# A decoder layer's second layer norm: scale by quarters on GpSimd instead of one VectorE chain

**Profile.** How to read it: one execution, slowest core, us unless ns; L and a number is a source line. 1 busy time by engine, 2 the same in 40 slices (tenths; PEclk the granted TensorE clock), 3 DMA queues, 4 the chain that set the end, 5 groups by cost and what they waited for, 6 DMA issues and landing times.

```text
span 170.8 us, 2952 instructions
## 1 busy us (share of the span) xinstructions
PE 135.8 (80%) x924; PEld 117.0 (69%) x924; DVE 111.5 (65%) x372; ACT 72.0 (42%) x198; POOL 77.4 (45%) x85
## 2 busy tenths in 40 slices
PE   7897999998899878999999998899999997000000
PEld 2685998896549635888889898799999997000000
DVE  0247889988595799745668658576656655061991
ACT  3455665630971859524333452254434331000063
POOL 8149100000800000477777777664777777740500
PEclk9999999999999999999999999999999999755555
DMA  4999999300000006011121111110011111448016
GB/s 130 323 365 389 391 338 417 140 4 0 0 0 6 0 0 265 10 48 35 28 66 50 37 50 42 41 35 20 31 42 50 46 45 46 131 174 232 15 49 197
DMA packets 11422, 18.31 MB, mean 107 GB/s; under 512 B 1666, under 2 KB 6660, under 8 KB 11152
## 3 DMA queue, kind: packets, MB, share of 16 engines
q1 hardware_dynamic: 9344, 14.69, 24.9%
q0 software_dynamic: 1920, 3.24, 6.5%
q10 hardware_dynamic: 144, 0.21, 0.5%
HBM read 12.73 MB, written 6.24 MB: 111 GB/s over the span
## 4 chain that ended last, share of the span: by engine, by line
PE 67%; DVE 15%; ACT 5%; issue 4%; DMA 4%; POOL 2%; ACTq 0%; SPq 0%; DVEq 0%; POOLq 0%
PE bank L701 15%; PE bank L685 9%; PE bank L687 9%; PE bank L686 9%; PE bank L436 3%; DMA x2g<-sum_d 3%; PE bank L466 3%; PE bank L475 3%; ACT x2g L830 2%; PE bank L494 2%; PE bank L428 2%; PE bank L444 2%; POOL sum_d L956 2%; PE bank L712 2%; DVE stats L1382 2%
## 5 line engine op out<-in xcount | busy, mean ns | idle before, releaser
L945 POOL DMA_INDIRECT xe<-x_d,gidx x30 | 30.8, 1025 | 32.3 <-DVE gidx L1343 23.4
L956 POOL DMA_INDIRECT sum_d<-x,idx x30 | 29.7, 989 | 12.1 <-issue 7.6
L701 PE MATMUL bank<-W,hT 128*128 128x128 f32 x248 | 30.9, 275 | 1.2 <-DVE hT L1192 0.7
L701 PEld LDWEIGHTS bank<-W,hT 128*128 128x128 f32 x248 | 29.8, 191 | 2.0 <-DVE hT L1192 1.0
L1192 DVE TENSOR_TENSOR hT<-bank,gel 128x512 f32<-128x512 f32 (+2 forms) x40 | 22.7, 570 | 12.4 <-PE bank L687 9.1
L865 ACT ACTIVATE gel<-bank 128x512 f32<-128x512 f32 (+2 forms) x40 | 19.9, 501 | 24.5 <-PE bank L687 23.5
L685 PE MATMUL bank<-xeTh,W1h 128*128 128x384 f32 (+1 forms) x48 | 15.9, 331 | 0.0
L936 POOL TENSOR_SCALAR x<-r,mv,rs 128x128 f32<-128x128 f32 x4 | 3.5, 890 | 26.0 <-DVE nmr L1075 26.0
L686 PE MATMUL bank<-xeTl,W1h 128*128 128x384 f32 (+1 forms) x48 | 14.9, 311 | 0.0
L687 PE MATMUL bank<-xeTh,W1l 128*128 128x384 f32 (+1 forms) x48 | 14.9, 310 | 0.0
L685 PE MATMUL bank<-x2Th,W1h 128*128 128x512 f32 x32 | 13.2, 414 | 0.3 <-DVE x2Tl L1283 0.3
(11 more groups left out here) (192 smaller groups left out, 286.9 us busy)
## 6 DMA issues: line engine op xcount, KB each, us to landing
W<-in_w SPq DMA_DIRECT2D x1, 2048.0 KB, 14.1
sum_d<-xe SPq DMA_DIRECT2D x1, 2048.0 KB, 20.7
x_d<-x2g SPq DMA_DIRECT2D x4, 276.0 KB, 2.1
xT<-in_xt SPq DMA_DIRECT2D x4, 256.0 KB, 4.8
ctxT<-in_ctxt SPq DMA_DIRECT2D x1, 1024.0 KB, 7.0
ctxT<-sum_d SPq DMA_DIRECT2D x2, 512.0 KB, 4.3
x2g<-sum_d SPq DMA_DIRECT2D x4, 256.0 KB, 4.8
out<-xT SPq DMA_DIRECT2D x4, 256.0 KB, 2.3
```

Of the source, the lines that this page charges most:

```text
L701: last = nc.tensor.matmul(pY[u % 2][:, t, :], hT[:, u % NH, c, P * t:P * (t + 1)], W2[:, e, c, :], start=(c == 0), stop=(c == 1))
L945: nc.gpsimd.indirect_dma_start(xe[:, s, b, :], None, x2_d[:, :], bass.IndirectOffsetOnAxis(ap=gidx[:, NBLK * s + b:NBLK * s + b + 1], axis=0),
L956: nc.gpsimd.indirect_dma_start(sum_d[:, :], bass.IndirectOffsetOnAxis(ap=idx[:, s, b:b + 1], axis=0), ye[s // 3][:, s % 3, b, :], None, bo ...
```

**Starting point.**

| What | Value |
| --- | --- |
| median of 3 runs | 172.8 us (172.51 to 173.44) |
| the profiled execution | 172.64 us, its span 170.8 us |
| busy: PE / DVE / POOL / ACT | 80% / 65% / 45% / 42% of the span |
| chain that ended last, by engine | PE 67%, DVE 15%, ACT 5% |
| table loads on ACT | 2, of 1.28 us each; gelu's at 66.49 us |
| squares on ACT | 54.97 to 59.20 us |
| the eight steps of VectorE's root, 128 x 16 each | 0.16 to 0.18 us each, from 59.23 us on |
| first matmul of the first dense unit | 65.66 us |
| last matmul | ends at 144.3 us |

**Reference program.**

```python
x = _layernorm(x + _L0_attn_ref(...), axis=-1)
x = _layernorm(x + _L0_xattn_ref(...), axis=-1)      # the second norm
x = _layernorm(x + _L0_ffn_ref(x, Wg, W1, W2), axis=-1)

def _layernorm(x, axis=-1, eps=1e-05):
    m = jnp.mean(x, axis=axis, keepdims=True)
    v = jnp.var(x, axis=axis, keepdims=True)
    return (x - m) / jnp.sqrt(v + eps)

logits = x @ Wg.T                                    # in _L0_ffn_ref
top_v, top_i = jax.lax.top_k(logits, K)
gates = jax.nn.softmax(top_v, axis=-1)
pos = jnp.cumsum(onehot, axis=0) - 1
keep = pos_f < cap
h = jax.nn.gelu(inp, approximate=False) * gate
```

**Patch.** The square takes a scale of 128^-1/2 and a bias of (eps/128)^1/2, so that the summed squares of a row are its variance plus eps (the cross term is a multiple of the row's sum, which the centring makes zero up to rounding). GpSimd raises each quarter's four columns to the power of -0.5 as soon as that quarter is squared, and ScalarE scales a quarter between the squares of others. VectorE's slot steps stand by themselves. A `Gelu` of one column stands before ScalarE's wait for `od`. Two PSUM tiles change banks, warming matmuls move, the first inverse block comes behind the first dense unit, and `x2_d` is stored in another order of quarters.

```diff
...
         one = sb("one", [P, 1])
         warm = sb("warm", [P, 1])
         negmean = sb("negmean", [P, 1])
+        power = sb("power", [P, 8])
+        eps_root = sb("eps_root", [P, 1])
         qr = sb("qr", [P, NT, FC])
         qm = sb("qm", [P, NT, FC])
 
...
         psd = bank[3][:, S:S + E]
         pr2 = [bank[i][:, :].rearrange("p (t d) -> p t d", d=D) for i in (5, 6, 7, 2)]
         pog = bank[1][:, P:P + NT * E].rearrange("p (t e) -> p t e", e=E)
-        ppos = bank[3][:, 0:NT * E].rearrange("p (t e) -> p t e", e=E)
+        ppos = bank[4][:, 0:NT * E].rearrange("p (t e) -> p t e", e=E)
         pidx = bank[2][:, 0:NCOL]
         pT = bank[5]
-        pT2 = [bank[4], bank[5], bank[5], bank[5]]
+        pT2 = [bank[5], bank[5], bank[5], bank[5]]
         pH = [bank[0], bank[1], bank[3], bank[4]]
         pY = [bank[6][:, :].rearrange("p (t n) -> p t n", n=D), bank[7][:, :].rearrange("p (t n) -> p t n", n=D)]
 
...
             sp.wait_ge(gates_ready, 1)
             sp.wait_ge(code_set, 1)
             sp.wait_ge(tok_set, 1)
-            for g in (0, 3, 1, 2):
+            for g in (0, 1, 3, 2):
                 sp.wait_ge(x2_set[g], 1)
                 sp.dma_start(x2_d.rearrange("(p t) d -> p t d", p=P)[:, 4 * g:4 * g + 4, :],
                              x2g[:, 4 * g:4 * g + 4, :]).then_inc(x2_stored, 16)
...
             def turn_x2(i):
 
                 pe.wait_ge(x2_set[i], 1)
-                if i == 1:
-                    pe.wait_ge(x2_set[0], 1)
-                if i >= 2:
+                if i >= 1:
                     pe.wait_ge(x2T_split, i)
                 for t in range(4):
                     last = nc.tensor.transpose(pT2[i][:, P * t:P * (t + 1)], x2g[:, 4 * i + t, 0:D], ident)
...
                     xh, xl = xeTh[:, u % 2, 0:P * n], xeTl[:, u % 2, 0:P * n]
                 for f, h in enumerate((0, 2, 1, 3)):
 
-                    if u == 0 and h == 2:
+                    if u == 0 and h == 3:
                         pe.wait_ge(keep_ready, 1)
                     if u >= 1:
                         pe.wait_ge(h_gelu if h < 2 else h_ready, 2 * u - 1 + h % 2)
...
                 last.then_inc(xeT_raw, 1)
 
             ranks()
-            keep_warm(14, bank[0])
+            keep_warm(2, bank[0])
             turn_x2(0)
-            keep_warm(4, bank[0])
-            inverse(range(0, 4), 1)
+            keep_warm(7, bank[0])
             up(0)
-            for g in range(1, 4):
+            for g in range(4):
                 inverse(range(4 * g, 4 * g + 4), g + 1)
             turn_x2(1)
             for u in range(1, len(dense)):
...
             nc.scalar.activation(cexp[:, :], pcorr, ACT.Exp, bias=ntop[:, 0:1]).then_inc(c_exp, 1)
             scale_k(1)
             norm1(3)
+            nc.scalar.activation(warm[:, :], one[:, :], ACT.Gelu)
 
             act.wait_ge(od_raw, 1)
             nc.scalar.activation(od[:, :], pod, ACT.Copy).then_inc(od_copied, 1)
...
             def squares(g):
 
                 act.wait_ge(O_raw[g], 1)
+                if g == 0:
+                    act.wait_ge(power_set, 2)
                 for t in range(4):
-                    last = nc.scalar.activation(x2g[:, 4 * g + t, 0:D], pr2[g][:, t, :], ACT.Square, accum_out=ssq[:, 4 * g + t:4 * g + t + 1])
+                    last = nc.scalar.activation(x2g[:, 4 * g + t, 0:D], pr2[g][:, t, :], ACT.Square, bias=eps_root[:, 0:1], scale=float(D) ** -0.5,
+                                                accum_out=ssq[:, 4 * g + t:4 * g + t + 1])
                 last.then_inc(squared, 1)
 
             def norm2(g):
 
-                act.wait_ge(x2_scale, 1)
+                act.wait_ge(x2_scale, g + 1)
                 for t in range(4):
                     last = nc.scalar.activation(x2g[:, 4 * g + t, 0:D], pr2[g][:, t, :], ACT.Copy, scale=rs[:, 4 * g + t:4 * g + t + 1])
                 last.then_inc(x2_set[g], 1)
...
                     act.wait_ge(h_raw, 4 * (u - 1))
                 nc.scalar.activation(xeTh[:, u % 2, 0:P * n], pT[:, 0:P * n], ACT.Copy).then_inc(xeT_high, 1)
 
-            for g in range(4):
-                squares(g)
+            squares(0)
+            squares(1)
+            norm2(0)
+            squares(2)
+            high_x2T(0)
+            squares(3)
+            norm2(1)
             gates()
-            norm2(0)
             norm2(3)
-            high_x2T(0)
-            norm2(1)
             norm2(2)
             gelu(0)
             high_x2T(1)
...
             order = Order(pool, pool_o)
             nc.gpsimd.memset(ones16[:, :], 1.0).then_inc(consts_set, 1)
             nc.gpsimd.memset(negmean[:, :], -1.0 / D)
+            nc.gpsimd.memset(power[:, :], -0.5).then_inc(power_set, 1)
+            nc.gpsimd.memset(eps_root[:, :], (LN_EPS / D) ** 0.5).then_inc(power_set, 1)
             nc.gpsimd.memset(one[:, :], 1.0).then_inc(one_set, 1)
             nc.gpsimd.memset(v[:, :, :, 0:HEADS], 1.0).then_inc(ones_set, 1)
             nc.gpsimd.memset(xe[:, :, :, :], 0.0).then_inc(xe_set, 1)
...
                 nc.gpsimd.tensor_tensor(x[:, j:j + 2, :], x[:, j:j + 2, :],
                                         vec[:, V_O:V_O + D].unsqueeze(1).broadcast_to([P, 2, D]), ALU.add).then_inc(xbias, 1)
 
+            pool.wait_ge(power_set, 2)
             pool.wait_ge(one_set, 1)
             nc.gpsimd.tensor_tensor(W[:, W_CC:W_CC + D], ident, negmean[:, 0:1].broadcast_to([P, D]), ALU.add).then_inc(mean_set, 1)
 
...
                         ye[s // 3][:, s % 3, b, :], None, bounds_check=2 * N - 1, oob_is_err=False
                         ).then_inc(placed_upper if e == E - 1 else placed_lower, 16)
 
+            def scale_x2(g):
+
+                pool.wait_ge(squared, g + 1)
+                nc.gpsimd.tensor_tensor(rs[:, 4 * g:4 * g + 4], ssq[:, 4 * g:4 * g + 4], power[:, 0:4], ALU.pow
+                                        ).then_inc(x2_scale, 1)
+
             norm1(2)
+            for g in range(4):
+                scale_x2(g)
             pool.wait_ge(sums_begun, 16)
             pool.wait_ge(gidx_ready, 1)
             pool.wait_ge(x2_stored, 64)
...
                     last = nc.vector.bn_aggr(mv[:, t, :], stats[:, t, :])
                 return order.mark(last)
 
-            def rsqrt_step(k, t0, t1, after, done=None, of_sums=False):
+            def rsqrt_step(k, t0, t1, after):
 
                 v, y, a = var[:, t0:t1], rs[:, t0:t1], ra[:, t0:t1]
                 order.wait(after)
-                if k == 0 and of_sums:
-                    ins = ts(v, ssq[:, t0:t1], 1.0 / D, LN_EPS, ALU.mult, ALU.add)
-                elif k == 0:
+                if k == 0:
                     ins = ts(v, mv[:, t0:t1, 1:2].rearrange("p t o -> p (t o)"), LN_EPS, None, ALU.add)
                 elif k == 1:
                     ins = ts(y.bitcast(I32), v.bitcast(I32), -0.5, RSQRT_SEED, ALU.mult, ALU.add)
...
                     ins = stt(y, a, 1.5000003, y, ALU.add, ALU.mult)
                 else:
                     ins = tt(a, a, v, ALU.mult)
-                if done:
-                    ins.then_inc(done, 1)
-                    return None
                 return order.mark(ins)
 
             def shift(t0, t1, after):
...
                 order.done(nc.vector.tensor_reduce(code[:, k, :], wt[:, :, :], AX.X, ALU.max))
                 return tt(oh[:, :, k, :], desc, code[:, k, :].unsqueeze(2).broadcast_to([P, NT, E]), ALU.is_equal)
 
-            def slots_and_scale():
-
-                def step(k):
-                    return rsqrt_step(k, 0, NT, scale_n, x2_scale if k == RSQRT_OPS - 1 else None, of_sums=True)
-
-                scale_n = gd_n
-                dve.wait_ge(pair_ready, 1)
-                side_n = order.mark(tt(side[:, :, :], oh[:, :, 1, :], oh[:, :, 0, :], ALU.subtract))
-                half_n = order.mark(ts(half[:, :, :], m16[:, :, :], 0.5, None, ALU.mult))
-                dve.wait_ge(squared, 4)
-                for k in range(2):
-                    scale_n = step(k)
+            def slots():
+
                 dve.wait_ge(pos_raw, 1)
                 n = order.mark(tt(ohs[:, :, :, :], oh[:, :, :, :], ppos.unsqueeze(2).broadcast_to([P, NT, 2, E]), ALU.mult))
-                scale_n = step(2)
+                keep_n = order.mark(ts(keep[:, :, :], ppos[:, :, 0:DENSE], float(AWAY + CAP), None, ALU.is_lt))
                 order.wait(n)
                 n = order.mark(nc.vector.tensor_reduce(slot[:, :, :].rearrange("p t k -> p (t k)"),
                                                        ohs[:, :, :, :].rearrange("p t k e -> p (t k) e"), AX.X, ALU.add))
-                scale_n = step(3)
-                ts(keep[:, :, :], ppos[:, :, 0:DENSE], float(AWAY + CAP), None, ALU.is_lt).then_inc(keep_ready, 1)
+                order.wait(keep_n)
+                dve.wait_ge(side_set, 1)
+                tt(side[:, :, 0:DENSE], side[:, :, 0:DENSE], keep[:, :, :], ALU.mult).then_inc(keep_ready, 1)
                 order.wait(n)
```

(43 more changed lines are left out.)

**Estimate beforehand.** The prediction took VectorE's work up to the row blocks, which TensorE's second expert unit awaits, as the bound. Starting 0.58 us earlier, saving about 0.5 and paying 0.2 back gave about 0.9: 172.8 - 0.9 = 171.9 us, range 171.1 to 173.2.

**Outcome.** The kernel now needs 1.1% more time.

The changed kernel takes 174.66 us (median of 4 runs, 174.18 to 175.71) against 172.88 us for the kernel before in the same comparison: a ratio of 1.0108, 95% interval 1.0055 to 1.0162. The forecast was 171.9 us in a range of 171.1 to 173.2; the time went the other way.

The account below looks back on a forecast made before the run.

Parts of the forecast that it names:

- The step that failed: First expert unit starts some 3 us earlier, but the gain is lost: TensorE waits for row blocks before the inverse table.
- the clock of 1.00: From 69 us TensorE is busy for 32.00 of 32 us at a granted clock of 1.00.
- a gain of 0.9 us: Row blocks end about 0.9 us earlier, and so do the second expert unit, gidx and the gathers.
- The power: GpSimd's power, priced by no earlier row, takes under 0.5 us.
- the premise that VectorE, not the layer norm, sets when the row blocks come: VectorE, nearly without a gap from 59.53 us on, is the bound before the inverse table.
- VectorE's own share: Slot steps start at 58.95 us, 0.58 earlier; the 2.0 us to the column block shrink by about 0.5.
- the 0.2 us that the moved logit product was given: The logit product moves behind VectorE's column block and costs 0.2 us again.
- the table load: Gelu's table load, 1.28 us, already overlapped the first expert unit; moving it brings nothing to the path.
- The named way to a slow kernel: GpSimd's power takes some 3 us, VectorE waits for the fourth scale before its row blocks; about 174.3 us.

**Why the prediction was wrong.**

- **The main cause of the loss is TensorE's clock, which the prediction left out.** It forecast 171.9 us; the kernel took 174.66, 1.1% over the kernel before. The change lets the first dense expert unit run almost 3 us earlier, while VectorE's row blocks (the one-hot rows from which TensorE makes the table of tokens by slot, its next work) come no sooner. So TensorE is busy for only 1.16 of the 4 us from 66 to 70 us (4.00 before), its granted clock falls from 1.00 to 0.50 for about 2.9 us, and the second and third dense units take 1.52 us longer. With nine warming matmuls (whose result is not used) put into that gap, and nothing else, the clock stayed at 1.00 and the kernel took 172.63 us, level with the kernel before (1.0008, interval 0.9982 to 1.0035). The Trainium skill, "TensorE: Matmul & The Clock Gate", section "What's actually happening", says that a gate sets the array's clock by how busy it has lately been; the trace agrees, with 0.50 after the thin stretch and 1.00 where it was filled.
- **The step that failed** is the sentence that the first unit's early start is lost because TensorE then waits for the row blocks. That it would be lost was right (its first matmul moved from 65.66 to 62.92 us, the second unit's did not gain). But the prediction counted that wait as free and carried the clock of 1.00, read in the stretch behind, over to a kernel whose stretch in front it had just emptied. The change also has nine warming matmuls in this stage where the kernel before had 18, all of them ahead of the first unit.
- **The sum.** The forecast was a gain of 0.9 us, all of it from earlier row blocks. By the profiles they came 0.26 us later, 1.16 us short of the forecast, and the clock cost 1.52 us, a term that the sum did not have: -0.9 + 1.16 + 1.52 is 1.78 us over the kernel before, and 174.66 against 172.88 us is 1.78. So close a fit is in part luck, for the changed kernel's own runs lie 1.5 us apart (174.18 to 175.71).
- **The power was mis-sized.** It was put under 0.5 us, which no run shows; it takes 1.00 us while VectorE stands still and 1.96 us beside VectorE's column compare. With it fell the premise that VectorE, not the layer norm, sets when the row blocks come: VectorE waited 1.28 us for the fourth power. With a multiply in its place (0.20 us) and the clock held, the row blocks end 0.61 us sooner than before instead of 0.26 us later, and the kernel takes 172.13 us (ratio 0.9967).
- **The squares were given no term.** They now come every 0.345 us a tile (55.66, 56.02, 56.36 us) instead of every 0.25, and ScalarE's scaling of the first quarter and a copy of its transpose stand between them. The last square starts 6.64 us after the first (62.30 us) instead of 3.76: about 1.4 us of that are the slower squares, about 1.5 us the work put between. So the fourth quarter is ready later, and 0.4 us of VectorE's wait stays even with a short operation in the power's place; which of the two it hangs on was not tried. The Trainium skill, "ScalarE: Activation LUTs", section "What ACT_TABLE_LOAD costs", gives about 93 ns more for each per-partition operand of an activation. The bias of the new squares is one, and the 0.09 us agree, though no run took the bias alone away.
- **Right: VectorE's own share.** The prediction let VectorE's slot steps start 0.58 us earlier and take 0.5 us less without the steps of the root between them. They start 0.72 us earlier (59.50 against 59.53 us, less the 0.69 us by which this run stands late), and from the slot product to the column block VectorE takes 1.51 us (59.50 to 61.01) where 2.00 us stood. From there to the last row block it takes 8.85 us instead of 7.38, which is the wait of 1.28 us for the power and the 0.2 us that the moved logit product was given.
- **Right: the table load.** Moving gelu's table load was to bring nothing to the path. It now runs from 51.97 to 53.25 us, before ScalarE's input for `od` is there, and later ScalarE stands idle for 3.29 us before the second quarter's copy; so it holds nothing up here.
- **The named way to a slow kernel** was a power of 3 us, at 174.3 us. The time came out near that figure by luck. The wait that it named did come, but at 1.28 us, and with the power in place and the clock held the kernel is level with the one before (1.0008): the power cost about what the rest of the change gained.

**What to carry to other kernels.**

When a change moves TensorE's work forward without moving what that work waits for next, look at the stretch that it leaves behind: here a stretch of 4 us in which TensorE was busy for 1.16 us cost 1.5 us afterwards, and nine warming matmuls gave it back. Move the warming matmuls with the work, to where the new gap is. Before a small operation goes to another engine, price it there, in that operation and beside what its neighbour runs at that moment.

**What was not expected of the hardware.**

- GpSimd's element-wise power of 128 x 4 elements takes 1.00 us while VectorE stands still and 1.04 us beside short VectorE operations (0.17 to 0.42 us each), its multiply of the same shape 0.20 to 0.24 us.
- The third of the four multiplies took 1.16 us instead of 0.20: it began 0.06 us after VectorE's 128 x 960 compare of two SBUF tensors (60.21 to 61.37) and ended 0.06 us after it (61.43). The third power, which began 0.07 us after the same compare, took 1.96 us. The Trainium skill, "SBUF — State Buffer", section "Who interferes with whom", says that a VectorE instruction with two SBUF inputs contends with a GpSimd instruction that reads SBUF. These times agree.
- Whether the clock falls can differ between runs of one program: with the multiply in the power's place, and nothing put into the gap, three of nine runs had a high mean clock (0.936 to 0.938, 171.76 to 172.47 us) and five a low one (0.919 to 0.922, 172.84 to 173.51 us); one lay between. Only one of the low ones was profiled; it shows the fall (0.78 from 70 to 75 us).
